# Rows sorted by expert in three phases of tiles, in place of all experts over all rows

### Which function is being tuned?

```python
c = fusion_W @ concat(mingru_stack(ln(x)), flip(mingru_stack(flip(ln(x))))) + fusion_b   # 4 layers each way
x = x + c
s = layernorm(x)
q, k, v = s@Wq+bq, s@Wk+bk, s@Wv+bv                  # 16 heads of width 8, 128 tokens per sequence
a = layernorm(s + softmax(q k^T / sqrt(8)) v @ Wo + bo) * ln1_g + ln1_b
expert = floor(a @ router_w + router_b) mod 4        # one of four experts for each row
y = 0
for e in range(4):
    y += where(expert == e, relu(a @ W1[e] + b1[e]) @ W2[e] + b2[e], 0)   # 128 -> 512 -> 128
x = x + layernorm(a + y) * ln2_g + ln2_b
```

### Which lines change?

**Experts.** Each row is written to its expert's list and only that expert is computed for it. A DRAM table `sorted_rows` has a region of 2048 rows for each expert. A row is 260 numbers (`ROW`): `xh`, the skip row `x1 + b2ln`, and its own index. For each group DVE makes the mask of experts (`route`), PE the running counts (`ranks`: two products with a triangle and with ones), DVE each row's place (`places`), and POOL scatters the four tiles by indirect DMA (`scatter_rows`). A region is read in tiles of 128 rows; 16 tiles and three for remainders make 19 (`NS`). The list grows in three phases, `PHASES = ((1, 5), (2, 4), (3, 10))`: five tiles are chosen when group 1 has been scattered, four after group 2, ten after group 3. `steering` (DVE, one partition) computes for each sorted tile its first row and its expert. After the last attention step PE works through the sorted tiles: one turn, one 128x512 product with W1 at the expert's offset (a register loaded from `steer`), four turns, one turn that adds the skip of `xh`, four 128x128 products. DVE adds b1 and b2 (b1 on the 512 columns) and takes the statistics, POOL takes the power (`spread`, for pairs of tiles), DVE finishes the row, POOL writes it to its place in the output by indirect DMA (`put`). W1 is no longer split. The table is filled with ones by one SP transfer early.

**Fills.** POOL no longer clears `b2_blk`, `h`, `sel` and `v_z`: ACT zeroes `sel` at the start and `v_z` in the last window of layer 0; layer 0 no longer adds turns of a cleared `h`; `b2_blk` is gone. `masks()` goes from ahead of the last x statistics to behind the layers.

**Order.** The attention loop is unrolled; `q_st` and `k_st` have two buffers, and the next group's front goes between the score steps. `weighted_values` of tile n-1 lies between the two halves of `score_step` of tile n. The coefficients of the group norms move from DVE to POOL (`coefficients`). The last group's scatter stands on POOL ahead of `put(1)` and `put(2)`.

```diff
+ROW = 2 * P + 4
+PHASES = ((1, 5), (2, 4), (3, 10))
...
-            pool.memset(b2_blk[:, :, :], 0.0).then_inc(s["pool_init"], 1)
-            for d in range(2):
-                pool.memset(h[d][:, :], 0.0).then_inc(s["pool_init"], 1)
-            pool.memset(sel[:, :, :, :].bitcast(F32), 0.0).then_inc(s["pool_init"], 1)
-            pool.memset(v_z[:, :], 0.0).then_inc(s["pool_init"], 1)
...
-                pool.tensor_scalar(w1_hi[:, e, :], w1_in[:, e, :], 1.0, 1.0, ALU.mult, ALU.mult).then_inc(s["w1_split"], 1)
...
+            def scatter_rows(g):
+                pool.wait_ge(s["place_r"], g + 1)
+                pool.wait_ge(s["xh1_r"], g + 1)
+                pool.wait_ge(s["x1b_r"], g + 1)
+                for t in range(TPC * g, TPC * g + TPC):
+                    pool.indirect_dma_start(table.ap(), bass.IndirectOffsetOnAxis(place[:, t:t + 1], 0),
+                                            pay[:, t, :], None).then_inc(scattered[g], 16)
...
+            for p in range(PAIRS_OF_TILES):
+                spread(p)
+                if p == 0:
+                    running_counts(NG - 1)
+                if p == 1:
+                    scatter_rows(NG - 1)
+                if p >= 1:
+                    put(2 * p - 1)
+                put(2 * p)
...
+            for i in range(NS):
+                b = phase_of(i)
+                if i == first_slot[b]:
+                    sp.wait_ge(s["steer_r"], b + 1)
+                    for g in range(PHASES[b - 1][0] + 1 if b else 0, PHASES[b][0] + 1):
+                        sp.wait_ge(scattered[g], 16 * TPC)
+                row = sp.value_load(steer[0:1, 2, i:i + 1], min_val=0, max_val=ROWS - P)
+                sp.dma_start(sorted_tile(i), table.ap()[bass.ds(row, P), :]).then_inc(tile_in[i], 16)
...
+            def hidden(i):
+                at = chosen[i] = pe.value_load(steer[0:1, 0, i:i + 1], min_val=0, max_val=(NE - 1) * DFF)
...
+                pe.matmul(bank[i % 2][:, :], xs[:, i % 4, :], w1_s[:, bass.ds(at, DFF)],
+                          start=True, stop=True).then_inc(s["hid_p"], 1)
...
+            def biased(i):
+                at = chosen[i] = dve.value_load(steer[0:1, 1, i:i + 1], min_val=0, max_val=(NE - 1) * P)
...
+                dve.tensor_tensor(hid[:, i % 2, :], bank[i % 2][:, :], b1_bc[:, bass.ds(at * FC, DFF)], ALU.add).then_inc(s["hid_r"], 1)
```

More of the change, by code:

```diff
@@ L165, in build @@
         r1 = gate_wT[:, :, 0:P]
[L166 to L181, removed]
@@ new lines, in build @@
+        PAIRS_OF_TILES = (NS + 1) // 2
+        MOST = max(n for _, n in PHASES)
+        table = nc.dram_tensor("sorted_rows", [ROWS, ROW], F32)
+        blank = sb("blank", [P, ROW])
+        pay = sb("pay", [P, NT, ROW])
+        xaT = sb("xaT", [P, CHUNK])
+        low_tri, ones_f = sb("low_tri", [P, P]), sb("ones_f", [P, P])
+        which = sb("which", [P, TPC, NE])
+        key, kf, ki, flag = sb("key", [P, TPC]), sb("kf", [P, TPC]), sb("ki", [P, TPC], I32), sb("flag", [P, TPC])
+        mask = sb("mask", [P, NT, NE])
@@ L342, in _ @@
[L342 to L350, removed]
+                sp.dma_start(w2_s[:, e * DFF:(e + 1) * DFF].rearrange("f (c d) -> f c d", d=P),
+                             w2[e].rearrange("(c f) d -> f c d", f=P)).then_inc(s["w2_in"], 16)
@@ L468, in group, with skip_rows @@
[L468 to L482, removed]
+            def skip_rows(g):
+                pool.wait_ge(s["x1_r"], g + 1)
+                pool.tensor_tensor(pay[:, TPC * g:TPC * g + TPC, P:2 * P], x1[:, :, :],
+                                   b2ln_bc[:, :].unsqueeze(1).to_broadcast([P, TPC, P]), ALU.add).then_inc(s["x1b_r"], 1)
@@ L485, in _ @@
+            if NS % 2 == 0:
+                put(NS - 1)
         @block.tensor
@@ new lines, in _ @@
+            turn_tile(0)
+            weighted_values(NT - 1)
+            for i in range(-1, NS + 1):
+                if i + 2 < NS:
+                    turn_tile(i + 2)
+                if i + 1 in first_slot[:-1]:
+                    pe.wait_ge(s["steer_r"], phase_of(i + 1) + 1)
+                if 0 <= i + 1 < NS:
+                    hidden(i + 1)
+                if i == 2:
+                    back_to_cols(NG - 1)
+                if i == 3:
+                    router(NG - 1)
+                if 0 <= i < NS:
+                    turn_hidden(i)
+                if 0 <= i - 1 < NS:
+                    output(i - 1)
+                if i == -1:
+                    project(NG - 1)
+                if i == 4:
+                    ranks(NG - 1)
@@ L1356, in _ @@
             ch = Chain(dve, s["dve2"])
-            low_parts(0, bank[0], bank[1])
-            dve.wait_ge(s["pool_init"], 9)
-            for half in range(HALVES):
-                maxima(0, 0, half)
+            masks()
+            low_keys(0, bank[1])
+            low_queries(0, bank[0])
+            dve.wait_ge(s["pool_init"], 4)
             dve.wait_ge(s["bc_in"], 16 * 4)
@@ new lines, in _ @@
+            dve.wait_ge(s["b12_in"], 16 * 2)
+            for i in range(-1, NS + 3):
+                if i + 1 in first_slot[:-1]:
+                    dve.wait_ge(s["steer_r"], phase_of(i + 1) + 1)
+                if i + 1 < NS:
+                    biased(i + 1)
+                if 0 <= i - 1 < NS:
+                    gathered(ch, i - 1)
+                if 0 <= i - 3:
+                    finished(ch, i - 3)
+                if i == -1:
+                    first = first_norm(NG - 1, norms)
+                if i == 1:
+                    finish_first(NG - 1, first)
+                if i == 3:
+                    route(ch, NG - 1)
+                if i == 4:
+                    places(ch, NG - 1)
+                    steering(ch, len(PHASES) - 1)
```

1025 lines of the change are left out of this document (557 added, 468 removed).

### Where does the old version spend its time?

How to read it: one execution, slowest core, us unless ns; L and a number is a source line. 1 busy time by engine, 2 the same in 40 slices (tenths; PEclk the granted TensorE clock), 3 DMA queues, 4 the chain that set the end, 5 groups by cost and what they waited for, 6 DMA issues and landing times.

```text
span 438.5 us, 8695 instructions
## 1 busy us (share of the span) xinstructions
PE 344.8 (79%) x3261; PEld 268.3 (61%) x3261; DVE 270.2 (62%) x760; ACT 209.7 (48%) x371; POOL 116.1 (26%) x215
## 2 busy tenths in 40 slices
PE   1564777777681776788699999899899889889991
PEld 0244555454461455666577779778779678686891
DVE  6996888988969232654444745576635755357117
ACT  2233989979974343225125535334563244413520
POOL 8116566657649010001000010330101230112221
PEclk9997999989986586659589989999899999996996
DMA  5700000000000000000000000000000000000000
GB/s 161 207 0 0 2 1 0 1 0 1 2 0 0 1 0 1 1 2 1 0 1 2 1 3 1 1 0 24 0 0 0 0 27 2 1 1 0 25 1 24
DMA packets 8968, 5.51 MB, mean 13 GB/s; under 512 B 700, under 2 KB 8424, under 8 KB 8936
## 3 DMA queue, kind: packets, MB, share of 16 engines
q1 hardware_dynamic: 8936, 5.07, 3.9%
HBM read 4.02 MB, written 1.05 MB: 12 GB/s over the span
## 4 chain that ended last, share of the span: by engine, by line
PE 52%; DVE 27%; POOL 8%; issue 8%; ACT 3%; DMA 1%; POOLq 0%; DVEq 0%; ACTq 0%
PE bank L757 10%; PE bank L690 9%; POOL ln_tmp L404 4%; DVE pair_st L1128 4%; DVE s_buf L1122 4%; PE bank L742 3%; PE scores L658 3%; PE bank L488 3%; PE bank L743 3%; PE bank L747 3%; PE scores L612 2%; DVE mneg L1241 2%; PE scores L661 2%; DVE tmp L272 1%; DVE xn L291 1%
## 5 line engine op out<-in xcount | busy, mean ns | idle before, releaser
L1241 DVE TENSOR_REDUCE mneg<-scores 128x8 bf16<-128x1024 f32 x32 | 39.1, 1223 | 53.0 <-PE scores L658 36.6
L1009 ACT ACTIVATE z_and_t<-bank,vec 128x512 f32<-128x512 f32 x64 | 43.6, 686 | 39.8 <-PE bank L747 39.6
L997 ACT ACTIVATE probs<-scores 128x1024 f32<-128x1024 f32 x32 | 32.8, 1025 | 55.9 <-PE scores L664 55.9
L450 POOL TENSOR_TENSOR a_bwd<-a_bwd,a_fwd 128x512 f32<-128x512 f32 x11 | 14.6, 1324 | 161.6 <-DVE a_fwd L1292 161.6
L757 PE MATMUL bank<-w_s,z_and_t 128*128 128x128 f32 x448 | 54.5, 277 | 0.0
L757 PEld LDWEIGHTS bank<-w_s,z_and_t 128*128 128x128 f32 x448 | 52.1, 192 | 3.3 <-ACT z_and_t L1009 2.3
L527 PE MATMUL scores<-ident,s_buf 128*128 128x128 f32 x64 | 18.8, 322 | 19.7 <-DVE n_buf L1140 17.7
L661 PE MATMUL scores<-q_st,k_st 32*128 32x128 f32 x256 | 31.1, 326 | 3.0 <-ACT mnegT L992 3.0
L742 PE MATMUL bank<-xa_hi,w_hi 128*128 128x512 f32 x64 | 30.5, 477 | 0.5
L661 PEld LDWEIGHTS scores<-q_st,k_st 32*128 32x128 f32 x256 | 26.3, 210 | 4.5 <-ACT mnegT L992 3.6
L527 PEld LDWEIGHTS scores<-ident,s_buf 128*128 128x128 f32 x64 | 10.7, 167 | 29.2 <-issue 29.2
(11 more groups left out here) (210 smaller groups left out, 831.7 us busy)
## 6 DMA issues: line engine op xcount, KB each, us to landing
x_rows<-in_x_dram SPq DMA_DIRECT2D x4, 256.0 KB, 3.3
probs<-in_L_ffn_W_dram SPq DMA_DIRECT2D x1, 1024.0 KB, 5.8
w_s<-in_L_ffn_W_dram SPq DMA_DIRECT2D x4, 256.0 KB, 6.6
out_dram<-ctx_rows SPq DMA_DIRECT2D x3, 256.0 KB, 2.3
ctx_rows<-in_ctx_dram SPq DMA_DIRECT2D x1, 256.0 KB, 3.1
out_dram<-ctx_rows SPq DMA_DIRECT2D x2, 128.0 KB, 1.9
fw_rows<-in_L_xcond_fusion_W_dram SPq DMA_DIRECT2D x1, 128.0 KB, 4.0
wq_s<-in_L_ffn_Wq_dram SPq DMA_DIRECT2D x1, 64.0 KB, 3.2
```

Of the source, the lines that this page charges most:

```text
L1009: act.activation(hid[:, e % 2, c, :], bank[6 + (c + flip) % 2][:, :], ACT.Relu, bias=col(R_B1 + FC * e + c)).then_inc(s["relu_r"], 1)
L1241: dve.tensor_reduce(mneg[:, t % 2, h::2, 0:4], max_banks, AX.X, ALU.max, negate=True).then_inc(s["mx_r"], 1)
```

### What were the times without the change?

| | |
|---|---|
| runs shown | 437.23, 439.08 and 443.4 us, median 439.08 |
| profiled execution | 440.74 us, of which the span is 438.5 |
| PE busy / DVE / ACT / POOL | 344.8 / 270.2 / 209.7 / 116.1 us |
| layers | to about 134 us of the span |
| attention and experts | from 165.6 us to the end |

### What was predicted before the run?

PE was taken to bound the kernel, busy 344.8 of 438.5 us. Attention start 152.3 + 128.6 + 16 + 4 = 300.9; plus sorted stage 84 and loads 4 = 388.9; + 2.24 - 1.66 gives 389 us, range 358 to 420.

### Faster or slower?

The kernel now needs 15.1% less time.

The changed kernel takes 373.38 us (median of 6 runs, 371.93 to 376.81), the kernel before 440.37 beside it: a ratio of 0.849 [0.843, 0.855], 67 us less. Forecast were 389, in a range of 358 to 420. The profiled execution took 371.93, its span is 369.7. Medians, ratios and intervals of the experiments leave out a few runs, the one in the trace of the fills among them, that took over 1.5% longer than the fastest of the same kernel, at a lower granted clock.

A forecast was written before the change was run, and what follows sets the result against it.

The forecast's parts named there:

- The fills: Before attention: without POOL's fills beside DVE's four-column instruction, 4.6 us come off the chain to the first scan.
- The W1 term: Before attention: without POOL's split of W1, DVE's norm of group 0 gets shorter, 5.5 us less (3 to 6).
- The 1.8 of the order: Before attention: group 1's fusion moves between DVE's two maxima, so the first score step starts 1.8 us earlier.
- 128.6 at full clock: Attention: written order followed with trace durations; the last tile's step starts 128.6 us behind the first.
- 16 for the clock: Attention: PE without expert filler loses clock; 10 us for three groups plus 6 for the last.
- 4 for DVE and POOL: Attention: DVE and POOL meet as at the start, since the norms' coefficients are on POOL now; 4 us.
- The 6 us for the last steps: Attention, last group: clock loss charged as 0.6 of the difference between full and half clock, 6 us.
- The pace of 3.05: Sorted stage: PE sets the pace with 3.05 us for each sorted tile.
- everything hides: Rival, chance 0.15: no clock loss, no meeting of DVE and POOL, no register load seen; 365 us.
- TensorE slow through attention: Rival, chance 0.2: attention groups keep the old group 0's slow clock, 45 us a group; 412 us in all.
- Register loads show: Rival, chance 0.1: in the sorted stage all 19 loads cost 1.09 us on the pace-setting engine; 406 us.
- POOL as the bound: Rival, chance 0.05: POOL's serial scatters and puts bound the sorted stage, 5.2 us each; 461 us, slower than before.

The follow-up runs named there:

- the trace of the fills: Changed kernel with four POOL fills put back at the places of the dropped ones, into a buffer written later anyway: 375.57 and 379.6 us, ratio 0.859.
- the earlier chain: Changed kernel with the last group's route, places, steering and ranks one tile earlier, its scatter at the first spread on POOL: 366.69 us, ratio 0.832.

### Why was the prediction right, and where its sum was not?

The forecast was 16 us too long: 20 in attention and 2 in the sorted stage, less 2.5 before attention and 3 between span and median.

- **Before attention**: forecast 152.3, measured 154.83, and 151 to 156 in the runs. The fills were right: 4.1 of the forecast 4.6 at the first scan, by adding them back; with `masks()` gone as well it came 5.8 earlier, forecast 6.2. The W1 term of 5.5 is 3.9, by putting the split back. The 1.8 of the order no run tests. From 132 to 144 us the clock was 0.52 to 0.58 in the runs that start attention at 155.7 or later, the one shown among them, and 0.67 to 0.73 in the earlier ones; their norm is 25.9 and 23.8 to 24.2 us ahead of the first exponential.
- **Attention**: forecast 148.6 from the first step to the last, measured 128.8 (154.8 to 283.6). This is the step of the sum that was mis-sized. I had followed 128.6 at full clock, and added 16 for the clock and 4 for DVE and POOL. In the run shown group 0 took 4 more than by hand (37.4 for 33.1, at a clock of 0.82). The last steps took 4 more as well (27.9 for 24.1), but 3.2 of that is PE's wait for the ranks of group 2, as the run that moves them shows. Groups 1 and 2 lost nothing to the clock, and were 7 quicker than followed: `steering`, priced at 3, hid, and for the other 4 the cause stays open. Runs that start attention early take 3 to 6 us more, at 0.95 and 0.92 in groups 1 and 2; that too is less than 16. I had taken the clock from group 0 of the kernel before, for an order that is not its order, and from its first 30 us alone: in its last 11 PE was busy throughout at 0.97, and all of it shows 0.70. With the weighted values put back where that kernel has them, attention takes 13.3 us more than in a run like it, so the old order accounts for two thirds of the 20 that I added; that the 148.6 of that run equals the forecast is chance. The 4 us for DVE meeting POOL did not appear. The 6 us for the last steps do not follow from the 0.6 given for them either: 0.6 of the 16.5 between full and half clock is 10 for a group, 7 for three of its four steps.
- **Sorted stage**: forecast 88 with the loads, measured 86.1 (283.6 to 369.7). Scatter at +31.0 (30.5), tenth W1 product at +41.4 (41.2, though its parts add up to 41.0), a wait of PE ahead of it of 4.6 (5.6), transfers of POOL 1.0 each and 1.3 apart (1.3). The pace of 3.05 was too long: I had priced a turn like a product, at 0.22, but a turn is one record and a product two, and four turns take 0.44; PE needs 2.41, DVE makes it 2.55. Against this came a tail of 11 us behind the last product in place of 6: `spread` and the last outputs take turns on POOL. That the stage comes out within 2 us is in part these two cancelling.
- **The rivals**: The one nearest to the measured time is *everything hides*, 365: it is 8 us off, the forecast 16. Of its three terms the meeting of DVE and POOL did hide, the loads did by half, and the clock's loss for the most part. TensorE slow through attention was not seen; the order of the steps is a good part of why, but with the weighted values late the groups take 38 to 40 us, and not 45. Register loads show on DVE, with 1.8 us for all. POOL as the bound is wrong: its transfers took 1.01 us (16 scatters) and 1.02 (15 outputs) while DVE was busy 17.5 of 23 us. By the Trainium skill ("SBUF — State Buffer", section "SBUF: two separate sides") they could have taken 3.1 us beside DVE's passes; this case's DVE work did not do that.
- The median lay 1.5 above the profiled execution, where before it lay 1.7 below: 3 us of the forecast's sum that nobody can read from a trace.

The mechanism, sorted rows in a stage that PE and a chain through POOL and SP bound, is as forecast. No run puts all experts back into the new order, so what the sorting alone is worth is read from the products that went, and not from an experiment. The sum of attention at full clock, 128.6, came out as the measured 128.8 only as a whole: its pieces were 1 to 6 us off in both directions, so this agreement is luck.

### What carries over to other kernels?

When work that filled an engine's waits is removed, do not take the clock of a stretch with the old order for the new one: look which waits the new order leaves on TensorE, and price the clock by those. Ask of a list that grows in phases which chain the early part covers: here nine early tiles were worth some 12 us and not their 19 to 23, and the chain behind them was the next thing to shorten. Compare the traces of two runs only where they reach the stage alike: here runs of the same instructions start attention up to 5 us apart, and an early start is lost again. On a serial queue, a transfer that waits for another engine's result costs the one behind it that wait too.

### What did the runs show of the hardware?

- A GpSimd indirect transfer of 128 rows kept GpSimd for 1.0 us and the next followed 1.3 behind; the rows of the last one landed 2.4 to 2.7 us after its issue.
- A register load took DVE about 0.5 us ahead of each tile (4.6 us in nine), and cost PE nothing behind a queue of products. The Trainium skill ("DMA: Bandwidth & Descriptors", section "Latency and other measured facts") gives about 600 ns as a floor; the waits seen here are 0.46 to 0.62 us, and the measurement decides.
- A wait of PE of 4.6 us ahead of the tenth tile was followed by a W1 product of 2.07 us in place of 1.02, half the clock (1.2 GHz); one of 1.7 us there (the earlier chain) was not. The length of the wait alone does not tell: in the changed kernel a wait of 2.0 us ahead of the last ranks was followed by output products of 1.91 us in place of 1.06, and without PE's load a wait of 3.1 ahead of the tenth tile by a W1 product of 1.03.
